# Two of eight butterfly steps per batch issued from GpSimd instead of VectorE in a fused decoder layer

### Which function is being tuned?

```python
def fwht(x):
    n = x.shape[-1]; x = x.reshape(-1, n); h = 1
    while h < n:
        x = x.reshape(-1, n // (2 * h), 2, h)
        a, b = (x[:, :, 0, :], x[:, :, 1, :])
        x = jnp.stack([a + b, a - b], axis=2).reshape(-1, n)
        h *= 2
    return x * (1.0 / np.sqrt(n))

def h_bitlinear(x, w):
    return jnp.einsum('bsh,oh->bso', act_quant(fwht(x)), weight_quant(w))

x = _layernorm(x + linear_attention(x))
x = _layernorm(x + cross_attention(x, ctx_512, ctx_512))
gate, up = h_bitlinear(x, w_gate), h_bitlinear(x, w_up)
x = _layernorm(x + h_bitlinear(silu(gate) * up, w_down))
```

### Which lines change?

The first two stages of tile 1, `c_fly.1.0` and `c_fly.1.1`, four operations per batch, go from VectorE's list to GpSimd's, ahead of `x_o.1` there (in the last batches ahead of `s_copy`, `d_ln` or `c_dn`). Stages 2 and 3 of tile 1 and all of tile 0 stay on VectorE. Nothing else in the lists moves. The operation itself is now in a helper that both engines call. The orders are shown for one batch; the other batches are changed alike.

```diff
@@ orders, "dve", one batch @@
-                c_up.3@1 c_fly.0.0@1 s_max.12@2 s_max.13@2 s_max.14@2 s_max.15@2 c_fly.0.1@1
-                s_mT.1@2 c_fly.0.2@1 c_fly.1.0@1 c_fly.0.3@1 c_fly.1.1@1 x_o.1@3 c_fly.1.2@1 c_H.0.1@1 c_fly.1.3@1
+                c_up.3@1 c_fly.0.0@1 s_max.12@2 s_max.13@2 s_max.14@2 s_max.15@2 c_fly.0.1@1
+                s_mT.1@2 c_fly.0.2@1 c_fly.0.3@1 x_o.1@3 c_fly.1.2@1 c_H.0.1@1 c_fly.1.3@1
@@ orders, "pool", one batch @@
-                c_dn.1@0 x_o.1@3
+                c_dn.1@0 c_fly.1.0@1 c_fly.1.1@1 x_o.1@3
@@ orders, "dve", the last batch @@
-                c_fly.0.0@15 c_fly.1.0@15
-                c_fly.0.1@15 c_fly.1.1@15 c_fly.0.2@15 c_fly.1.2@15 c_fly.0.3@15 c_fly.1.3@15
+                c_fly.0.0@15 c_fly.0.1@15 c_fly.0.2@15 c_fly.1.2@15 c_fly.0.3@15 c_fly.1.3@15
@@ the operation @@
+        def butterfly(ops, t, s):
+            other = (act_e, act_f[:, :, :])[t]
+            src, dst = (act_d[:, t, :, :], other) if s % 2 == 0 else (other, act_d[:, t, :, :])
+            src, dst = (v.rearrange("p (a two b) t -> p a two (b t)", a=2 ** s, two=2) for v in (src, dst))
+            for j, op in enumerate((ALU.add, ALU.subtract)):
+                ops.tensor_tensor(dst[:, :, j, :], src[:, :, 0, :], src[:, :, 1, :], op).then_inc(fly[t].sem, 1)
@@ class Vector, c_fly @@
                         after(dve, fly[t], n, 2 * s)
-                    other = (act_e, act_f[:, :, :])[t]
-                    src, dst = (act_d[:, t, :, :], other) if s % 2 == 0 else (other, act_d[:, t, :, :])
-                    src, dst = (v.rearrange("p (a two b) t -> p a two (b t)", a=2 ** s, two=2) for v in (src, dst))
-                    for j, op in enumerate((ALU.add, ALU.subtract)):
-                        nc.vector.tensor_tensor(dst[:, :, j, :], src[:, :, 0, :], src[:, :, 1, :], op)\
-                            .then_inc(fly[t].sem, 1)
+                    butterfly(nc.vector, t, s)
@@ class Pool @@
+                def c_fly(self, n, t, s):
+                    if s == 0:
+                        after(pool, d_made, n)
+                        after(pool, fly[t], n - 1)
+                    else:
+                        after(pool, fly[t], n, 2 * s)
+                    butterfly(nc.gpsimd, t, s)
```

More of the change, by code:

```diff
@@ L418, in decoder_layer @@
                 s_max.10@1 s_max.11@1 x_q.3@2 c_gate.0@0 x_ctx@2 c_gate.1@0 c_up.0@0 c_up.1@0 c_gate.2@0 c_gate.3@0 c_up.2@0
[L419 to L469, removed]
@@ L470, in decoder_layer @@
-                x_k.1@12 c_dn.1@9 s_max.0@11 c_norm.1@9 x_v.1@12 s_max.1@11 s_max.2@11 s_max.3@11 s_max.4@11 d_hx@10 s_max.5@11
-                s_max.6@11 d_diag@10 s_max.7@11 d_qx@10 x_c@12 s_mT.0@11 s_max.8@11 x_q.3@12 c_gate.0@10 x_ctx@12 s_max.9@11
-                c_gate.1@10 c_up.0@10 s_max.10@11 c_up.1@10 s_max.11@11 c_gate.2@10 c_gate.3@10 c_up.2@10 c_up.3@10 c_fly.0.0@10
-                s_max.12@11 s_max.13@11 s_max.14@11 s_max.15@11 c_fly.0.1@10 s_mT.1@11 c_fly.0.2@10 c_fly.1.0@10 c_fly.0.3@10
@@ L474, in decoder_layer @@
-                c_fly.1.1@10 x_o.1@12 c_fly.1.2@10 c_H.0.1@10 c_fly.1.3@10 s_out.0@11 c_qd.0@10 x_norm@12 c_H.1.1@10 s_out.1@11
-                x_split@12 d_ln@11 c_dn.0@10 x_q2@12 d_norm@11 c_qd.1@10 c_norm.0@10 d_had@11 x_k.1@13 c_dn.1@10 s_max.0@12
-                c_norm.1@10 x_v.1@13 s_max.1@12 s_max.2@12 s_max.3@12 s_max.4@12 d_hx@11 s_max.5@12 s_max.6@12 d_diag@11
-                s_max.7@12 d_qx@11 x_c@13 s_mT.0@12 s_max.8@12 x_q.3@13 c_gate.0@11 x_ctx@13 s_max.9@12 c_gate.1@11 c_up.0@11
@@ L478, in decoder_layer @@
-                s_max.10@12 c_up.1@11 s_max.11@12 c_gate.2@11 c_gate.3@11 c_up.2@11 c_up.3@11 c_fly.0.0@11 s_max.12@12
-                s_max.13@12 s_max.14@12 s_max.15@12 c_fly.0.1@11 s_mT.1@12 c_fly.0.2@11 c_fly.1.0@11 c_fly.0.3@11 c_fly.1.1@11
-                x_o.1@13 c_fly.1.2@11 c_H.0.1@11 c_fly.1.3@11 s_out.0@12 c_qd.0@11 x_norm@13 c_H.1.1@11 s_out.1@12 x_split@13
-                d_ln@12 c_dn.0@11 c_qd.1@11 x_q2@13 d_norm@12 c_norm.0@11 d_had@12 x_k.1@14 c_dn.1@11 c_norm.1@11 s_max.0@13
@@ L482, in decoder_layer @@
-                x_v.1@14 s_max.1@13 s_max.2@13 s_max.3@13 s_max.4@13 d_hx@12 s_max.5@13 s_max.6@13 s_max.7@13 d_diag@12 d_qx@12
+                c_up.3@0 c_fly.0.0@0 s_max.12@1 s_max.13@1 s_max.14@1 s_max.15@1 c_fly.0.1@0 s_mT.1@1 c_fly.0.2@0 c_fly.0.3@0
+                x_o.1@2 c_fly.1.2@0 c_H.0.1@0 c_fly.1.3@0 s_out.0@1 c_qd.0@0 x_norm@2 c_H.1.1@0 s_out.1@1 x_split@2 c_dn.0@0
+                d_ln@1 x_q2@2 c_qd.1@0 c_norm.0@0 d_norm@1 d_had@1 x_k.1@3 c_dn.1@0 s_max.0@2 c_norm.1@0 x_v.1@3 s_max.1@2
@@ new lines, in decoder_layer @@
+                s_max.2@2 s_max.3@2 s_max.4@2 d_hx@1 s_max.5@2 s_max.6@2 s_max.7@2 d_diag@1 d_qx@1 s_max.8@2 s_mT.0@2 x_c@3
+                x_q.3@3 c_gate.0@1 x_ctx@3 s_max.9@2 c_gate.1@1 c_up.0@1 s_max.10@2 c_up.1@1 s_max.11@2 c_gate.2@1 c_gate.3@1
+                c_up.2@1 c_up.3@1 c_fly.0.0@1 s_max.12@2 s_max.13@2 s_max.14@2 s_max.15@2 c_fly.0.1@1 s_mT.1@2 c_fly.0.2@1
+                c_fly.0.3@1 x_o.1@3 c_fly.1.2@1 c_H.0.1@1 c_fly.1.3@1 s_out.0@2 c_qd.0@1 x_norm@3 c_H.1.1@1 s_out.1@2 x_split@3
@@ new lines, in decoder_layer @@
+                d_ln@2 c_dn.0@1 x_q2@3 d_norm@2 c_qd.1@1 d_had@2 c_norm.0@1 x_k.1@4 c_dn.1@1 s_max.0@3 c_norm.1@1 x_v.1@4
+                s_max.1@3 s_max.2@3 s_max.3@3 s_max.4@3 d_hx@2 s_max.5@3 s_max.6@3 s_max.7@3 d_diag@2 d_qx@2 s_max.8@3 s_mT.0@3
+                x_c@4 x_q.3@4 c_gate.0@2 x_ctx@4 s_max.9@3 c_gate.1@2 c_up.0@2 s_max.10@3 c_up.1@2 s_max.11@3 c_gate.2@2
+                c_gate.3@2 c_up.2@2 c_up.3@2 c_fly.0.0@2 s_max.12@3 s_max.13@3 s_max.14@3 s_max.15@3 c_fly.0.1@2 s_mT.1@3
+                c_fly.0.2@2 c_fly.0.3@2 x_o.1@4 c_fly.1.2@2 c_H.0.1@2 c_fly.1.3@2 s_out.0@3 c_qd.0@2 x_norm@4 c_H.1.1@2
@@ new lines, in decoder_layer @@
+                s_out.1@3 x_split@4 d_ln@3 c_dn.0@2 d_norm@3 x_q2@4 c_qd.1@2 d_had@3 c_norm.0@2 x_k.1@5 c_dn.1@2 s_max.0@4
+                c_norm.1@2 x_v.1@5 s_max.1@4 s_max.2@4 s_max.3@4 s_max.4@4 d_hx@3 s_max.5@4 s_max.6@4 d_diag@3 s_max.7@4 d_qx@3
+                x_c@5 s_mT.0@4 s_max.8@4 x_q.3@5 c_gate.0@3 x_ctx@5 s_max.9@4 c_gate.1@3 c_up.0@3 s_max.10@4 c_up.1@3 s_max.11@4
+                c_gate.2@3 c_gate.3@3 c_up.2@3 c_up.3@3 c_fly.0.0@3 s_max.12@4 s_max.13@4 s_max.14@4 s_max.15@4 c_fly.0.1@3
@@ new lines, in decoder_layer @@
+                s_mT.1@4 c_fly.0.2@3 c_fly.0.3@3 x_o.1@5 c_fly.1.2@3 c_H.0.1@3 c_fly.1.3@3 s_out.0@4 c_qd.0@3 x_norm@5 c_H.1.1@3
+                s_out.1@4 x_split@5 d_ln@4 c_dn.0@3 d_norm@4 x_q2@5 c_qd.1@3 c_norm.0@3 d_had@4 x_k.1@6 c_dn.1@3 s_max.0@5
+                c_norm.1@3 x_v.1@6 s_max.1@5 s_max.2@5 s_max.3@5 s_max.4@5 d_hx@4 s_max.5@5 s_max.6@5 d_diag@4 s_max.7@5 d_qx@4
+                x_c@6 s_mT.0@5 s_max.8@5 x_q.3@6 c_gate.0@4 x_ctx@6 s_max.9@5 c_gate.1@4 c_up.0@4 s_max.10@5 c_up.1@4 s_max.11@5
@@ new lines, in decoder_layer @@
+                c_gate.2@4 c_gate.3@4 c_up.2@4 c_up.3@4 c_fly.0.0@4 s_max.12@5 s_max.13@5 s_max.14@5 s_max.15@5 c_fly.0.1@4
+                s_mT.1@5 c_fly.0.2@4 c_fly.0.3@4 x_o.1@6 c_fly.1.2@4 c_H.0.1@4 c_fly.1.3@4 s_out.0@5 c_qd.0@4 x_norm@6 c_H.1.1@4
+                s_out.1@5 x_split@6 d_ln@5 c_dn.0@4 d_norm@5 x_q2@6 c_qd.1@4 c_norm.0@4 d_had@5 x_k.1@7 c_dn.1@4 s_max.0@6
+                c_norm.1@4 x_v.1@7 s_max.1@6 s_max.2@6 s_max.3@6 s_max.4@6 d_hx@5 s_max.5@6 s_max.6@6 d_diag@5 s_max.7@6 d_qx@5
@@ new lines, in decoder_layer @@
+                x_c@7 s_mT.0@6 s_max.8@6 x_q.3@7 c_gate.0@5 x_ctx@7 s_max.9@6 c_gate.1@5 c_up.0@5 s_max.10@6 c_up.1@5 s_max.11@6
+                c_gate.2@5 c_gate.3@5 c_up.2@5 c_up.3@5 c_fly.0.0@5 s_max.12@6 s_max.13@6 s_max.14@6 s_max.15@6 c_fly.0.1@5
+                s_mT.1@6 c_fly.0.2@5 c_fly.0.3@5 x_o.1@7 c_fly.1.2@5 c_H.0.1@5 c_fly.1.3@5 s_out.0@6 c_qd.0@5 x_norm@7 c_H.1.1@5
+                s_out.1@6 x_split@7 d_ln@6 c_dn.0@5 d_norm@6 x_q2@7 c_qd.1@5 c_norm.0@5 d_had@6 x_k.1@8 c_dn.1@5 s_max.0@7
@@ new lines, in decoder_layer @@
+                c_norm.1@5 x_v.1@8 s_max.1@7 s_max.2@7 s_max.3@7 s_max.4@7 d_hx@6 s_max.5@7 s_max.6@7 d_diag@6 s_max.7@7 d_qx@6
+                x_c@8 s_mT.0@7 s_max.8@7 x_q.3@8 c_gate.0@6 x_ctx@8 s_max.9@7 c_gate.1@6 c_up.0@6 s_max.10@7 c_up.1@6 s_max.11@7
+                c_gate.2@6 c_gate.3@6 c_up.2@6 c_up.3@6 c_fly.0.0@6 s_max.12@7 s_max.13@7 s_max.14@7 s_max.15@7 c_fly.0.1@6
+                s_mT.1@7 c_fly.0.2@6 c_fly.0.3@6 x_o.1@8 c_fly.1.2@6 c_H.0.1@6 c_fly.1.3@6 s_out.0@7 c_qd.0@6 x_norm@8 c_H.1.1@6
@@ new lines, in decoder_layer @@
+                s_out.1@7 x_split@8 d_ln@7 c_dn.0@6 d_norm@7 x_q2@8 c_qd.1@6 c_norm.0@6 d_had@7 x_k.1@9 c_dn.1@6 s_max.0@8
+                c_norm.1@6 x_v.1@9 s_max.1@8 s_max.2@8 s_max.3@8 s_max.4@8 d_hx@7 s_max.5@8 s_max.6@8 d_diag@7 s_max.7@8 d_qx@7
+                x_c@9 s_mT.0@8 s_max.8@8 x_q.3@9 c_gate.0@7 x_ctx@9 s_max.9@8 c_gate.1@7 c_up.0@7 s_max.10@8 c_up.1@7 s_max.11@8
```

(34 more changed lines are left out.)

45 lines of the change are left out of this document (28 added, 17 removed).

### What did one profiled run look like?

How to read it: one execution, slowest core, us unless ns; L and a number is a source line. 1 busy time by engine, 2 the same in 40 slices (tenths; PEclk the granted TensorE clock), 3 DMA queues, 4 the chain that set the end, 5 groups by cost and what they waited for, 6 DMA issues and landing times.

```text
span 1636.1 us, 27926 instructions
## 1 busy us (share of the span) xinstructions
PE 1518.8 (93%) x11350; PEld 1103.7 (67%) x11366; DVE 1434.1 (88%) x1775; ACT 856.9 (52%) x924; POOL 206.2 (13%) x154
## 2 busy tenths in 40 slices
...
DMA packets 100132, 75.88 MB, mean 46 GB/s; under 512 B 6044, under 2 KB 85148, under 8 KB 99496
## 3 DMA queue, kind: packets, MB, share of 16 engines
...
...
## 4 chain that ended last, share of the span: by engine, by line
PE 82%; DVE 9%; ACT 4%; issue 3%; POOL 1%; DMA 0%; SPq 0%; POOLq 0%; DVEq 0%; ACTq 0%
PE psum L824 19%; PE psum L955 13%; PE psum L886 8%; PE psum L974 7%; PE psum L992 7%; PE psum L844 6%; PE psum L865 6%; PE psum L899 6%; DVE mneg L1305 2%; ACT attn_mem L1026 2%; PE psum L928 2%; PE psum L910 2%; PE psum L984 1%; PE psum L822 1%; ACT ffn_mem L1023 1%
## 5 line engine op out<-in xcount | busy, mean ns | idle before, releaser
L1305 DVE TENSOR_REDUCE mneg<-psum 128x4 f32<-128x1024 f32 x256 | 301.6, 1216 | 15.4 <-PE psum L865 13.3
L1026 ACT ACTIVATE attn_mem<-psum 128x1024 f32<-128x1024 f32 x256 | 253.2, 1028 | 78.1 <-PE psum L899 73.2
L1023 ACT ACTIVATE ffn_mem<-psum 128x1024 f32<-128x1024 f32 (+1 forms) x112 | 104.2, 935 | 263.1 <-PE psum L920 136.2
L899 PE MATMUL psum<-attn_mem,kst 98*128 98x512 bf16 x512 | 144.8, 387 | 11.3 <-ACT ffn_mem L1023 4.4
L865 PE MATMUL psum<-kst,attn_mem 96*128 96x256 bf16 x1024 | 141.8, 275 | 11.5 <-DVE mneg L1305 7.2
L1412 DVE TENSOR_TENSOR ffn_mem<-ffn_mem 128x1024 f32<-128x1024 f32 x128 | 150.2, 1212 | 0.5
L886 PE MATMUL psum<-attn_mem,vpad 128*32 128x256 f32 x2048 | 138.8, 388 | 9.0 <-ACT attn_mem L1026 7.9
L974 PE MATMUL psum<-had,ffn_mem 128*128 128x128 f32 x1024 | 125.3, 279 | 18.8 <-DVE ffn_mem L1412 18.1
L974 PEld LDWEIGHTS psum<-had,ffn_mem 128*128 128x128 f32 x1024 | 121.6, 194 | 29.7 <-issue 24.3
L865 PEld LDWEIGHTS psum<-kst,attn_mem 96*128 96x128 bf16 x1024 | 94.3, 98 | 51.9 <-DVE mneg L1305 10.9
L992 PE MATMUL psum<-downT,qdT 128*128 128x512 fp8e4 x512 | 118.5, 386 | 7.3 <-ACT qdT L1023 7.3
...
## 6 DMA issues: line engine op xcount, KB each, us to landing
...
```

Source lines behind the costliest of these rows:

```text
L899: last = mm(region(v, n)[:, h * L:(h + 2) * L], kst[0:KM, g, t * P:(t + 1) * P], qst[0:KM, GQ * g + h:GQ * g + h + 2, :], start=True, stop ...
L1023: return nc.scalar.activation(dst, src, ACT.Copy)
L1026: return nc.scalar.activation(dst, src, ACT.Exp, **kw)
L1305: nc.vector.tensor_reduce(mneg[:, h, t, GQ * g:GQ * (g + 1)], region(f"max{u}", n).rearrange("p (h t) -> p h t", h=GQ), AX_X, ALU.max, neg ...
```

### How long did it take before?

| | |
|---|---|
| time, median of 3 runs | 1643.77 us (1641.07 to 1644.63) |
| the profiled execution | 1637.97 us, span 1636.1 us |
| PE busy | 1518.8 us, 93% of the span |
| DVE busy | 1434.1 us, 88% |
| ACT busy | 856.9 us, 52% |
| POOL busy | 206.2 us, 13% |
| mean granted TensorE clock | 0.973 |
| butterflies (L1412), DVE | 256 operations, medians 1.207 to 1.210 us |
| PE at `c_H` (L974) waiting for L1412 | 18.1 us in 2 waits, the longest 17.4 us, behind the last batch's butterflies |
| chain that ended last | PE 82%, DVE 9%, ACT 4%, issue 3%, POOL 1% |

### What happened to the run time?

Run time went up by 2.9%.

| | before | after |
|---|---|---|
| median | 1641.82 us (1641.07 to 1644.63, 6 runs) | 1687.94 us (1683.92 to 1695.75, 6 runs) |
| ratio | | 1.0286, 95% interval 1.0256 to 1.0317 |
| span of the profiled execution | 1636.1 us | 1683.4 us |
| butterflies on DVE, ffn_mem<-ffn_mem, 128 of them | mean 1.21 us | mean 1.80 us |
| DVE busy | 1434.1 us | 1437.7 us |

The account below looks back on a forecast made before the run. TensorE was taken as the limit mid-kernel, busy 91.45 of 92.45 us per batch. Losses of 28 us over 14 batches plus 5 us at the end, less about 1 us, gave 32 us: 1675 us, between 1646 and 1694.

Parts of the forecast that it names:

- The time taken off VectorE is worth almost nothing: Mid-kernel: four operations taken from DVE, 4.8 us per batch, free time that PE does not wait for.
- GpSimd needs about 2.8 us for one operation of 1024 columns: POOL's added work: 0.69 us for 256 columns, so about 2.8 us for 1024, four 11 us.
- The engines take turns: First butterflies: DVE reading two SBUF inputs and POOL hold each other up; tile 0's second operation waits 2 to 2.7 us.
- the strongest way to the other side: DVE's back-to-back operations keep their turn, POOL runs only under the row maxima, PE sees nothing, small waits go: 1641 us.
- The row maxima shift: Mid-kernel: the first wait of 2 to 2.7 us also shifts the row maxima of 777.58, whose banks PE refills soon after.
- Two more waits of VectorE in stage 1: After the first wait of 2 to 2.7 us, two more waits hit stage 1.
- tile 0's end at 793.3 to 795.7: Batch with first butterfly at 775.3: tile 0 ends then instead of at 791.8, and PE loses 1.3 to 2.8 us.
- PE loses about 2 us per batch: Mid-kernel: PE loses 1.3 to 2.8 us per batch, say 2 us, over 14 batches 28 us.
- About 22 us ahead of PE in the last batch: Last batch: ten DVE operations (11.4) and four POOL (11) nearly in series, instead of 14 (16 us); 5 us more.
- About 1 us of waits for ScalarE (ACT) given back: Whole sum: about 1 us of ACT waits given back, taken off the 28 + 5 us of loss.

### Why was the prediction right, and where its steps were off?

**The main cause.** GpSimd's butterflies read SBUF at the same time as VectorE's butterflies, which take two inputs from SBUF, and the two engines then run one after the other. In each batch the second operation of VectorE's first pair waits for GpSimd's first operation (3.39 us instead of 1.21), and the same happens in the second pair. The first hold-up delays by 2.2 us the row maxima of the attention scores, which stand behind it in VectorE's list. TensorE fills the PSUM banks again that these have read; it had about 1 us to spare there, so it now waits 1.1 us and then another 0.5 us. TensorE is the engine that sets the time in the middle of the kernel, and a batch there takes 95.0 to 95.7 us instead of 92.45. With GpSimd adding constants at the same place and VectorE's work untouched the kernel took 1688.1 us, against 1687.94 with the change; with GpSimd writing only, for the same 12 us per batch, it took 1643.0 us, against 1641.2 for the kernel before. (That 1688.1 and 1687.94 agree so closely is chance: with the constants a batch in the middle lost 3.4 us and the last one nothing, with the change 3.0 us and the last one 3.5.)

**Point by point:**

- *The time taken off VectorE is worth almost nothing, as TensorE is busy for 91.45 of 92.45 us of a batch.* Right. With the four operations done by nobody the kernel took 1638.8 us, 0.14% less than before, and a batch in the middle still 92.48 us.
- *GpSimd needs about 2.8 us for one operation of 1024 columns, from 0.69 us for 256.* Too high: undisturbed it takes 2.34 us (the fixed part of a short operation was scaled along), 1.9 times VectorE's 1.21. The Trainium skill, page GPSIMD Engine Reference, section 3.1, gives a ratio of 1.96 for an addition of 2048 columns in float32; the trace agrees. The mean of 3.33 us that the profile after shows for the operations of stage 0 is 2.34 us of work and a wait for VectorE.
- *The engines take turns.* Right, and more regular than the rows before could tell: one VectorE operation, one GpSimd operation, one VectorE operation, each waiting for nearly the whole of the other (2.18 us of 2.34). Turns came even though VectorE's next operation was at hand: it did not keep its turn, and so the strongest way to the other side (1641 us) did not come about. The Trainium skill, page SBUF — State Buffer, sections SBUF: two separate sides and Who interferes with whom, describes an exclusive lock, held for a whole instruction, between a VectorE instruction with two SBUF inputs and a GpSimd instruction that reads SBUF, and none against one that only writes; the runs agree in both halves, 4.54 us for a pair against 2.36.
- *The row maxima shift, and PE refills their banks soon after.* Right, and this is most of the loss in the middle. Counted from the first butterfly, TensorE comes 1.99 us later to the first of the matmuls that make the scores behind the maxima, and a further 0.56 us later to the fourth, since the row that is made of the maxima sits behind VectorE's second pair. Together 2.55 us, the 95.0 us of a period without a change of clock.
- *Two more waits of VectorE in stage 1, and tile 0's end at 793.3 to 795.7 then holds up PE.* This step failed. There was one more wait, not two, and TensorE never waited for tile 0 in the middle of the kernel. The end itself came where it was forecast, 18.5 us after the first butterfly instead of 16.5, which is 793.8 on the forecast's scale: VectorE lost 4.4 us in two waits, and one of the two stages that it was spared (2.3 us) had stood ahead of tile 0's end. But the waits for the row maxima had made TensorE 2.6 us late by then, so it started on tile 0 1.7 us after VectorE was done, where it had been 1.2 us before. The forecast end also does not follow from its terms: three waits of 2 to 2.7 us less 2.3 us give 795.5 to 797.6. Where VectorE kept all its butterflies beside GpSimd's additions of constants, tile 0 ended after 20.7 us, and TensorE did wait for it, 0.4 us in eight of twelve periods.
- *PE loses about 2 us per batch, 28 us in 14 batches.* Under-sized: 2.55 us, and in nine of twelve periods 0.6 to 0.7 us more with a lower granted clock (last section), 3.03 us in the mean. From batch 0 to batch 12 this is 36.4 us where the forecast had 24, and it makes most of the step from 1675 to 1688.
- *About 22 us ahead of PE in the last batch instead of 16, 5 us more.* The right mechanism, over-sized with the 2.8 us per operation (and 22 less 16 is 6, not 5): from the first butterfly to the first matmul on tile 0 it took 20.2 us instead of 16.1, TensorE's wait there 21.5 instead of 17.4 us. In the batch before, TensorE waited 1.05 us for tile 0, where it had not waited.
- *About 1 us of waits for ScalarE (ACT) given back.* Not seen: in the middle of the kernel TensorE still waits for it 0.34 and 0.32 us per batch, as before.

**How much lies in the place alone.** With all work left where the change put it, and GpSimd only made to begin after VectorE's first pair, the kernel took 1661.2 us, 1.3% over the one before instead of 2.9%. GpSimd's first pair then falls beside the row maxima, which read PSUM, and neither engine feels the other (4.67 us for its two, 4.79 us for the four maxima). What stays is the second pair, which meets VectorE's butterflies in either case (a batch in the middle took 93.4 us), and the last batches.

What no run tells apart is how much of the 8.2 us lost in the three periods from batch 12 to batch 15 belongs to the turns and how much to the clock. From batch 13 to batch 14 the granted clock was 0.95 in the profile before and 0.92 after, and the stretch took 95.4 and 98.9 us. In the kernel with GpSimd's memsets, which has the same work there as before, it was 0.88 and 100.6 us, and with the four operations done by nobody 0.88 and 100.4 us. The 3.4 us lost in this stretch can therefore come about without any turns. The 3.5 us lost behind the last batch's first butterfly are the turns: the clock was 0.73 there before and 0.74 after, four of VectorE's operations ahead of tile 0's end took 3.3 us instead of 1.2, four others (4.6 us) were spared, and TensorE's wait for tile 0 grew by 4.1 us.
